# Attention with experts on eight cores: stages of 256 tokens, half of the shared stage behind the experts

## The edit

Attention becomes a software pipeline over eight stages of 256 tokens: while stage i is in its core (scores, numerator, state), TensorE does the QKV projections of stage i+1 and the output projection of stage i-1 between the core's steps; LayerNorms of stages i+2 and i-1 sit in the same order on VectorE. Buffers of a stage are doubled, and QK matmuls have 256 columns in place of 512. The prefix counts and slot arithmetic of the routing are spread between the products of the shared part's first quarter. Of the shared part, quarters 0 and 2 run ahead of the experts, 1 and 3 behind them, with ws1 and ws2 loaded a second time into the places that the last expert block gives up, and the transposed input of these quarters stored to DRAM and read back. The first expert's pieces are placed so that most can be loaded during the second early quarter. The scatter waits for steps of the shared part. The final mixing uses three buffers and runs beside the late quarters; tiles of late quarters take the shared result straight from PSUM. The zero fill of the experts' blocks waits for the first V projection.

The diff, cut to its core:

```diff
+EARLY = (0, 2)
+LATE = (1, 3)
+SHARED = EARLY + LATE
+PLACE = [28, 29, 30, 24, 25, 26, 27] + list(range(8, 24)) + list(range(8)) + list(range(31, 36))
...
-    xq = [sb(f"xq{i}", 4 * D, F32) for i in range(2)]
-    xnb = sb("xnb", 4 * D, BF16)
-    xn2b = sb("xn2b", 4 * D, BF16)
-    xnT = sb("xnT", NF * QT, BF16)
-    qk = sb("qk", 2 * NF * QT, BF16)
-    vA = sb("vA", 4 * 16 * 65, BF16)
+    xq = [sb(f"xq{i}", 2 * D, F32) for i in range(4)]
+    xnb = sb("xnb", 2 * D, BF16)
+    xn2b = sb("xn2b", 2 * D, BF16)
+    xnT = [sb(f"xnT{i}", NF * HT, BF16) for i in range(2)]
+    attnT = [sb(f"attnT{i}", NF * HT, BF16) for i in range(2)]
+    qk = [sb(f"qk{i}", 2 * NF * HT, BF16) for i in range(2)]
+    vA = [sb(f"vA{i}", 2 * 16 * 65, BF16) for i in range(2)]
+    ysb = sb("ysb", 2 * D, F32)
...
     ws1b = sb("ws1b", NSC * 2048, BF16)
+    xs = [sb(f"xs{i}", 4 * D, BF16) for i in range(2)]
+    sb("hole", 3 * 2048, BF16)
     ws2b = sb("ws2b", NSC * D, BF16)
...
+    def place(c, count=1):
+        return wexp[:, PLACE[c] * 2048:(PLACE[c] + count) * 2048]
+
+    fx = [place(28 + i).bitcast(F32) for i in range(3)]
+    xtL = place(16, 4)
+    sactL = wexp[:, 31 * 2048:35 * 2048]
+    sgaL = wexp[:, 35 * 2048:36 * 2048].bitcast(F32)
...
+        def project_qk(i, p):
+            h = i + 1
+            if not 0 <= h < NH:
+                return
+            b = filler_bank("qk", 8 * h + p)
+            m = p // 4
+            if h == 0 and p % 4 == 0:
+                t.wait_ge(s_wat[m], 64)
+            if p == 0:
+                t.wait_ge(s_tev, TRANSPOSE["xn", 2 * h + 1] + 1)
+            for u in range(2):
+                f = 2 * (p % 4) + u
                 for j in range(NF):
                     c0 = m * 8192 + j * D + f * 128
-                    i = t.matmul(bank[u % 2][:, :], watt[:, c0:c0 + 128], xnT[:, j * QT:(j + 1) * QT],
+                    z = t.matmul(b[:, u * HT:(u + 1) * HT], watt[:, c0:c0 + 128], xnT[h % 2][:, j * HT:(j + 1) * HT],
                                  start=(j == 0), stop=(j == NF - 1))
...
+            z.then_inc(s_pj, 1)
...
+        for i in range(-2, NH + 2):
+            core = 0 <= i < NH
+            if core:
+                keys_T(i, 0)
+                scores(i, 0, 0)
+                scores(i, 0, 1)
+            logits(i)
+            project_o(i, 0)
+            project_o(i, 1)
+            if core:
+                scores(i, 0, 2)
+                scores(i, 0, 3)
+            project_o(i, 2)
+            project_o(i, 3)
+            if core:
+                num_den(i, 0, 0)
+                num_den(i, 0, 1)
+            project_qk(i, 0)
+            project_qk(i, 1)
+            if core:
+                num_den(i, 0, 2)
+                num_den(i, 0, 3)
+                state(i, 0)
+            project_qk(i, 2)
+            project_qk(i, 3)
+            if core:
+                att_T(i, 0)
+                keys_T(i, 1)
+                scores(i, 1, 0)
+                scores(i, 1, 1)
+            project_qk(i, 4)
+            project_qk(i, 5)
+            if core:
+                scores(i, 1, 2)
+                scores(i, 1, 3)
+            project_qk(i, 6)
+            project_qk(i, 7)
+            if core:
+                num_den(i, 1, 0)
+                num_den(i, 1, 1)
+            project_v(i, 0)
+            project_v(i, 1)
+            if core:
+                num_den(i, 1, 2)
+                num_den(i, 1, 3)
+                state(i, 1)
+            project_v(i, 2)
+            project_v(i, 3)
+            if core:
+                att_T(i, 1)
+            if 0 <= i + 2 < NH:
+                for u in range(2):
+                    t.wait_ge(s_xn, 2 * (i + 2) + u + 1)
+                    transposed("xn", 2 * (i + 2) + u, lambda j: xnb[:, u * D + j * 128:u * D + (j + 1) * 128])
+            if 0 <= i - 1 < NH:
+                for u in range(2):
+                    t.wait_ge(s_xn2, 2 * (i - 1) + u + 1)
+                    transposed("xn2", 2 * (i - 1) + u, lambda j: xn2b[:, u * D + j * 128:u * D + (j + 1) * 128])
...
+        def shared_up(r, sc):
+            u = NSC * r + sc
+            late = SHARED[r] in LATE
+            if u == 0:
+                t.wait_ge(s_ws1, 16 * NSC)
+            if late:
+                if r == 2:
+                    t.wait_ge(s_wc[sc], 16 * (NB + 1))
+                t.wait_ge(s_xtl, 16)
+            if u >= 2:
+                t.wait_ge(s_sact, u - 1)
+            for ag in range(2):
+                for j in range(NF):
+                    c0 = (PLACE[sc] if late else sc) * 2048 + ag * 1024 + j * 128
+                    x0 = j * 2 * QT + (r - 2) * QT if late else j * T + SHARED[r] * QT
+                    i = t.matmul(bank[2 * (u % 2) + ag][:, :], (wexp if late else ws1b)[:, c0:c0 + 128],
+                                 (xtL if late else xn2T)[:, x0:x0 + QT],
+                                 start=(j == 0), stop=(j == NF - 1))
+            i.then_inc(s_sup, 1)
...
+        for r in range(2):
+            for sc in range(NSC):
+                shared_up(r, sc)
+                if r == 0 and sc == 3:
+                    prefix_counts()
+            shared_down(r)
...
+        for r in range(2, 4):
+            for sc in range(NSC):
+                shared_up(r, sc)
+            shared_down(r)
...
+        for i in range(-2, NH + 2):
+            core = 0 <= i < NH
+            if core:
+                mask(i, 0, 0)
+                mask(i, 0, 1)
+            add_br(i)
+            stats_x(i)
+            if core:
+                mask(i, 0, 2)
+                mask(i, 0, 3)
+            stats_y(i)
+            first_root(i)
+            if core:
+                divide(i, 0, 0)
+                divide(i, 0, 1)
+            elu(i, 0)
+            elu(i, 1)
+            if core:
+                divide(i, 0, 2)
+                divide(i, 0, 3)
+                add_state(i, 0)
+            elu(i, 2)
+            elu(i, 3)
+            first_reciprocal(i)
+            residual(i)
+            if core:
+                mask(i, 1, 0)
+                mask(i, 1, 1)
+            normalise_x(i)
+            elu(i, 4)
+            elu(i, 5)
+            second_root(i)
+            if core:
+                mask(i, 1, 2)
+                mask(i, 1, 3)
+            elu(i, 6)
+            elu(i, 7)
+            if core:
+                divide(i, 1, 0)
+                divide(i, 1, 1)
+                divide(i, 1, 2)
+                divide(i, 1, 3)
+                add_state(i, 1)
+            normalise_x1(i)
...
+        for r in range(2, 4):
+            for sc in range(NSC):
+                shared_product(r, sc)
+                n = 4 * SHARED[r - 2] + (sc - 4) // 3
+                if sc < 4:
+                    if sc == 0 and r == 3:
+                        mix_out(4 * SHARED[1] - 1)
+                elif (sc - 4) % 3 == 0:
+                    mix_rows(n)
+                elif (sc - 4) % 3 == 1:
+                    mix_stats(n)
+                else:
+                    mix_out(n)
+            for i4 in range(4):
+                n = 4 * SHARED[r] + i4
+                i = n % 3
+                for h in range(2):
+                    v.wait_ge(s_sdn, 8 * r + 2 * i4 + h + 1)
+                    if h == 0:
+                        v.wait_ge(s_out[i], turn(n - 3))
+                    v.tensor_tensor(fy[i][:, h * 512:h * 512 + 512], bank[4 + h][:, :], bs2[:, h * 512:h * 512 + 512],
+                                    ALU.add).then_inc(s_ysh, 1)
+                    if h == 0 and i4 > 0:
+                        mix_out(n - 1)
+                v.wait_ge(s_ysh, 8 * r + 2 * i4 + 2)
+                mix_rows(n)
+                mix_stats(n)
+        mix_out(NT - 1)
...
                 n = 4 * q + i
+                if n < 4:
+                    g.wait_ge(s_sup, 12 + n)
+                elif n < 8:
+                    g.wait_ge(s_sdn, 2 * (n - 3))
+                else:
+                    g.wait_ge(s_sup, NSC + n - 7)
                 for slot in (slot1, slot2):
                     g.indirect_dma_start(
                         out=xg, out_offset=bass.IndirectOffsetOnAxis(ap=slot[:, n:n + 1], axis=0),
                         in_=xs[q % 2][:, i * D:(i + 1) * D], in_offset=None).then_inc(s_scat[q % 2], 16)
...
         for s in range(NB):
             for c in range(NCH):
                 if s == 0:
-                    if c == 0:
-                        g.wait_ge(s_sup, NSC * NQ)
-                    elif c == NRC:
-                        g.wait_ge(s_sdn, 8 * NQ)
-                        g.wait_ge(s_yshst[0], 8 * NT)
-                        g.wait_ge(s_yshst[1], 8 * NT)
+                    if c == 3:
                         g.wait_ge(s_scat[0], 16 * 16)
                         g.wait_ge(s_scat[1], 16 * 16)
+                    elif 7 <= c <= 23:
+                        g.wait_ge(s_sup, NSC + min(c - 6, NSC))
+                        if c == 23:
+                            g.wait_ge(s_xts, 16)
```

(174 more changed lines are left out.)

821 lines of the change are left out of this document (459 added, 362 removed).

## The computation

```
x = x + LN(attn(LN(x)))
  attn: q,k,v = x@Wq.T, x@Wk.T, x@Wv.T (16 heads of 64); q,k = elu+1
        causal linear attention in chunks of 128 with a carried state S, z
        out = num/den + 1e-12, then @ Wo.T
x = x + LN(ffn(LN(x)))
  shared:  ys = geglu(x@Ws1 + bs1) @ Ws2 + bs2          1024 -> 2*2048 -> 1024
  router:  top 2 of 12 by x@Wr + br, softmax(/1.5)
  experts: geglu(x@We1[e] + be1[e]) @ We2[e] + be2[e]   1024 -> 2*3072 -> 1024
  out = ys + sum of the two experts' rows, weighted
```

## Where the time went without the edit

| | us |
|---|---|
| time, median of 3 runs (lowest, highest) | 3300.34 (3224.22, 3302.39) |
| profiled execution, its own time | 3226.74 |
| its span (slowest of 8 cores, core 3) | 3225.0 |
| span of the fastest core | 3101.4 |
| PE busy | 2541.0 (79%) |
| DVE busy | 839.6 (26%) |
| ACT busy | 557.4 (17%) |
| POOL busy | 1097.7 (34%) |

### One profiled run, no edit

How to read it: one execution, slowest core, us unless ns; L and a number is a source line. 1 busy time by engine, 2 the same in 40 slices (tenths; PEclk the granted TensorE clock), 3 DMA queues, 4 the chain that set the end, 5 groups by cost and what they waited for, 6 DMA issues and landing times.

```text
span 3225.0 us, 46654 instructions; the slowest of 8 cores (3101.4 to 3225.0 us)
## 1 busy us (share of the span) xinstructions
PE 2541.0 (79%) x17616; PEld 1674.4 (52%) x17616; DVE 839.6 (26%) x1640; ACT 557.4 (17%) x999; POOL 1097.7 (34%) x1136
## 2 busy tenths in 40 slices
PE   5676767559997199999999989999779999689700
PEld 2333333324443177666777656777547766466500
DVE  3445354422121022212222111222112212112256
ACT  2231313111110022211122111122112211111100
POOL 1000000030002255555555545555435555355011
PEclk9675858679998599999999999999999999999855
DMA  9410114370005929999996993239991179996266
GB/s 216 137 57 27 40 37 74 81 201 27 27 27 97 197 48 176 169 181 161 183 219 143 218 178 60 54 59 187 182 150 28 28 132 184 183 201 136 76 231 238
DMA packets 194678, 407.03 MB, mean 126 GB/s; under 512 B 89968, under 2 KB 90656, under 8 KB 194464
## 3 DMA queue, kind: packets, MB, share of 16 engines
q0 software_dynamic: 157792, 287.82, 51.0%
q1 hardware_dynamic: 36672, 116.24, 10.7%
HBM read 1137.20 MB, written 80.22 MB: 377 GB/s over the span
## 4 chain that ended last, share of the span: by engine, by line
PE 73%; DVE 7%; another core or an unknown queue 6%; DMA 6%; issue 4%; ACT 3%; POOL 0%; DVEq 0%; SPq 0%; ACTq 0%; POOLq 0%
PE b L423 34%; PE b L440 18%; PE b L385 6%; PE b L396 3%; PE b L244 2%; PE b L265 2%; PE b L345 2%; DVE t_st L538 2%; PE b L277 2%; DMA t_fx<-x1d 2%; DMA t_bi<-be,t_idxb 2%; PE b L310 1%; PE b L314 1%; DMA out<-t_fy 1%
## 5 line engine op out<-in xcount | busy, mean ns | idle before, releaser
L839 POOL DMA_INDIRECT t_wexp<-we,t_idxw x972 | 961.4, 989 | 1183.3 <-PE b L423 427.9
L423 PE MATMUL b<-t_xT,t_wexp 128*128 128x256 bf16 x10368 | 1185.6, 276 | 152.4 <-DVE t_act L750 66.6
L423 PEld LDWEIGHTS b<-t_xT,t_wexp 128*128 128x128 bf16 x10368 | 1016.6, 99 | 318.0 <-issue 188.0
L440 PE MATMUL b<-t_wexp,t_act 128*128 128x512 bf16 x2592 | 574.1, 381 | 40.5 <-DMA t_wexp<-we,t_idxw 40.4
L750 DVE SCALAR_TENSOR_TENSOR t_act<-b,t_bi,t_ga 128x256 bf16<-128x256 f32 x648 | 306.7, 483 | 1033.1 <-ACT t_ga L519 934.2
L519 ACT ACTIVATE t_ga<-b,t_bi 128x256 f32<-128x256 f32 x648 | 298.8, 473 | 1583.4 <-PE b L423 1126.4
L440 PEld LDWEIGHTS b<-t_wexp,t_act 128*128 128x128 bf16 x2592 | 250.9, 98 | 351.8 <-issue 63.4
L385 PE MATMUL b<-t_xn2T,t_ws1b 128*128 128x512 bf16 x1024 | 230.3, 388 | 24.9 <-issue 14.0
L758 DVE TENSOR_TENSOR t_yb<-b,t_b 128x512 f32<-128x512 f32 x108 | 67.1, 684 | 587.8 <-PE b L440 567.3
L783 POOL DMA_DIRECT2D t_ws1b<-ws x16 | 8.5, 547 | 592.9 <-PE b L265 523.2
L385 PEld LDWEIGHTS b<-t_xn2T,t_ws1b 128*128 128x128 bf16 x1024 | 101.7, 100 | 152.6 <-issue 37.6
(11 more groups left out here) (123 smaller groups left out, 1179.1 us busy)
## 6 DMA issues: line engine op xcount, KB each, us to landing
yg<-t_yb SPq DMA_DIRECT2D x27, 1024.0 KB
t_wexp<-we,t_idxw POOLq DMA_INDIRECT x972
xg<-t_xn2T SPq DMA_DIRECT2D x27, 512.0 KB, 37.1
t_xb<-xg SPq DMA_DIRECT2D x27, 512.0 KB
t_xq<-x SPq DMA_DIRECT2D x4, 2048.0 KB, 16.0
t_watt<-wat POOLq DMA_DIRECT2D x16, 512.0 KB, 47.0
x1d<-t_xq SPq DMA_DIRECT2D x4, 2048.0 KB, 7.5
t_ws1b<-ws POOLq DMA_DIRECT2D x16, 512.0 KB, 10.7
```

The costliest lines, as they stand in the source:

```text
L423: i = t.matmul(bank[u % 3][:, ag * B:(ag + 1) * B], wexp[:, c0:c0 + 128], xT[s % 2][:, j * B:(j + 1) * B], start=(j == 0), stop=(j == NF - 1))
L440: i = t.matmul(bank[4 + 2 * tt + h][:, :], act[:, sc * B + tt * 128:sc * B + (tt + 1) * 128], wexp[:, c0:c0 + 512], start=(sc == 0), stop= ...
L839: g.indirect_dma_start(out=wexp[:, c * 2048:(c + 1) * 2048], out_offset=None, in_=we, in_offset=bass.IndirectOffsetOnAxis(ap=idxw[:, s:s + ...
```

## On the chip

Faster: a run takes 11.3% less time than it did.

The change makes the kernel faster: 2876.14 us median of 10 runs (lowest 2850.02, highest 3159.83) against 3296.96 us for the kernel before (10 runs, 3224.22 to 3388.04). The ratio is 0.8866 with a 95% interval of 0.8813 to 0.8919. Some runs of both kernels, the profiled run of the changed kernel among them, have one die that is slower at a lower clock, and the ratio leaves them out. In that profiled run core 1 is the slowest, with 2900.3 us. Core 3, the slowest core of the kernel before and of most other runs of the changed kernel, took 2861.8 us in it, about as elsewhere (2847.9 to 2864.0 in most), so all that follows compares core 3 with core 3.

A forecast was written before the change was run, and what follows sets the result against it. Three of four phases' seams were taken to leave TensorE idle or slow. Savings of 155 + 20 + 70 + 150 = 395 us off 3227 gave about 2830, stated as 2850 us because some runs are longer, range 2760 to 2930.

The forecast's parts named there:

- the pipeline of attention: Attention and routing, 665 us before: projections between the core's steps bring it to 500 us plus 10 for routing, saving 155 us.
- The stage of 50 us: Attention pipeline: each of eight stages needs some 39 us of PE and 37 of DVE, taken as 50 us.
- 110 us for the start, the drain and the routing: Attention outside the eight stages: 100 us for first weight loads, first projections and drain, 10 for routing.
- Scatter paced: Shared part, 386 us for 339 busy: PE stalls where DMA is saturated; pacing the scatter gives back 20 us.
- The wait ahead of the experts: Between shared part and experts, 77 us: bias first and most pieces loaded early leave some 7 us, saving 70.
- the early loads keep the other stalls: Shared part: early weight loads keep the PE stalls that pacing the scatter, worth 20 us, does not remove.
- Experts untouched: Expert phase: its 1916 us are not touched by the change.
- 150 us saved at the end: After the experts PE idles 181 us; two shared quarters cover this but for 30 us, saving 150.
- slower late tiles and instruction stalls: End of the kernel: together with the last tile's mixing and store, these leave 30 us uncovered.
- its way to a slower kernel: Fixed order makes stages 110 us at half clock, reload starves the late half: near 3310 us; slower by over 2% 0.01.

## Review

### Why the prediction was right, and where a term was off

The time lay in the range (2850 predicted, 2760 to 2930; measured median 2876.14), and the change is faster as forecast, by a ratio of 0.8866. The forecast saving, 395 us, is 32 more than the 363.2 that core 3 shows between the two traces. Part of this nearness is luck: the attention came out 19 us and the scatter 8 us better than said, the end 43 us, the wait ahead of the experts 9 us and the experts 7 us worse. Step by step, on core 3:

**Main cause: the pipeline of attention, 173.8 of 363.2 us.** The prediction said 155 saved, since PE and DVE took turns and neither filled the 665 us. The first shared matmul moved from 654.2 to 480.4 us. With stages of 256 tokens and doubled buffers kept, but the core done by itself and the projections behind it, it came at 594.9: so 114.5 us are the projections between the core's steps, some 49 of them matmuls that run faster (PE busy 424.6 us at a granted clock of 0.79, then 375.3 at 0.92; the 256 of the output projection alone 67.7, then 58.1) and 64 waits. The other 59 are saved in that run too; in the kernel before TensorE stood 92.9 us, four times 23, for the residual and LayerNorms of a quarter, and in that run this wait is 26.6 us. That the 59 come from there is read from the waits, and no run shows it alone. The mechanism was right. The stage of 50 us was nearly right too: measured are 52, against 78 for as many tokens before. What was sized too large is the rest, 110 us for the start, the drain and the routing; of the 480.4 us, eight stages of 52.3 leave 62. And one reading was off: 429 us busy times the mean clock of 0.73 isn't the work at full clock, as that mean counts the idle time, which shows 0.5 (the 1.2 GHz level of the full 2.4). The same product is 307 us for the 654 us before, 335 with the projections bunched and 345 with the change, for matmuls of the same columns.

**Scatter paced: 20 us predicted, about 28 measured.** With all four quarters ahead of the experts and the rest of the change kept, the shared part took 367.7 us where it took 395.8. The gain lies at its start: the up products of the first quarter took 67 us in that run, 65 in the changed kernel and 91 before. Before, beside the scatter, four of ScalarE's Gelus began 7.9, 18.6, 20.5 and 7.2 us after the end of the matmuls that they read; with the change none of that quarter begins more than 5 us after them. It is a gain of the cores that had the stall; on core 5 these products took 61 us before and 65 after, and the whole shared part 345.3 us before and 347.4 in that run. No run undoes the pacing alone.

**The wait ahead of the experts: 70 predicted, 61.2 measured, and part of it paid elsewhere.** With the loads put back behind the early half this wait was 53.5 us longer, which is nearly all of it; the bias row first and the rest of the change are worth the other 8. The prediction had said that the early loads keep the other stalls, and on core 3 they do: with the loads put back the early half was 26.8 us shorter. The early load is worth some 27 to 37 us net on core 3, as the early half itself varies by 10 us between runs. On core 5 it costs nothing (177.7 us with the loads, 177.9 without).

The prediction took these stalls for TensorE standing still where DMA is saturated. The largest, 20.98 us in the chain, is a late signal: TensorE had ended two up products (16 matmuls each, which a Gelu then reads) by 616.1 us, and ScalarE and GpSimd, which both wait for its semaphore, went on only at 632.5 and 633.2. Full DMA engines go with it but do not suffice. In 620 to 640 us TensorE did 16 matmuls on core 3 beside the loads (DMA share 1.04), 81 there without them (share 0.00), and 84 on core 5 beside them (1.03). What held the signal is not shown. The Trainium skill, "Runtime: NRT & Kernel Launch", section "Instruction fetch mechanics", says that instructions are fetched in blocks of 16 KiB, 256 instructions each. The trace agrees on the size (154 packets with 2.52 MB on one instruction queue, 16.4 KB each), but a late block does not explain this wait: its engines waited for a semaphore, and no instruction packet is recorded on core 3 from 617 to 663 us.

**Experts untouched: +7.0 us.** The runs differ by as much on core 3 (1870.6 to 1884.9 us in this stretch). On core 5 it is +19.3 us, and 1.6 with the second load of the shared weights left out, so there the reload seems to slow the last blocks too.

**The term that was off: 150 us saved at the end.** The prediction took the 181 us of idle TensorE as covered by two shared quarters but for 30 us. With all quarters put back ahead of the experts the kernel took 2948.85 us: moving half behind them is worth 84 us, and the new mixing loop with three buffers another 23.5 (183.9 to 160.4 us), 107.5 together in place of 150. Behind the last expert matmul 240.5 us remain. Of these 172 are the work of two quarters (twice the 86 us that a quarter took on core 5 before, where nothing stalled) and 30 were foreseen; 68 are lost, and the runs name them.

- 19.8 us are the second load of the shared weights. With it left out the stretch took 220.7 us (on core 5 57 less). Its 24 pieces use the DMA engines while the last expert rows are stored and gathered; the store took 13.33 us with it and 4.12 without, the gather 21.34 and 9.65. VectorE meets the first mixing step in its fixed order between two products, waits there for the gathered rows, and the products and TensorE wait with it.
- 25.7 us are the root in the mixing. With Sqrt replaced by Identity as well, the stretch took 195.0 us. Each root among the Gelus makes ScalarE load another table and load the Gelu's again, 1.28 us each, 19 loads in all, and three up products with a tile took 12.25 us where three without the loads take 10.4. The Trainium skill, "ScalarE: Activation LUTs", section "What ACT_TABLE_LOAD costs", has 1283 ns for the load and about 1380 ns of drain besides. The trace agrees on the load, 1.28 us, and shows no such drain: the second load of a pair begins 0.03 us or less after the root, and both loads and the root take 2.9 us. That this saving would be the same with the reload in place is not shown.
- The last 23 us (195.0 against 172) are 14.5 us behind the last matmul, in which the last tile is mixed, and 8.5 in the matmuls before it, which run with tiles beside them.

The prediction had named "slower late tiles and instruction stalls" for its 30 us. It missed the root, and named the second load only in its way to a slower kernel, at no price in the sum.

Moving the first four tiles' mixing away from the wait did not help in the time (ratio 0.8858): the wait went, but with a tile to every two products instead of three the next quarter's up products took 99.0 us in place of 73.7, 11.59 us a tile. That the table changes set these 11.59 us is likely by what they cost elsewhere (25.7 us), and no run shows that order without them.

### What to carry to other kernels

Putting independent matmuls between the steps of a ping-pong with VectorE pays twice: the waits are filled, and the granted clock rises, so also the old matmuls get shorter; compare the length of a stage, as a mean clock over a stretch with idle time tells neither the work nor the speed of the busy part. When epilogue work is moved beside a matmul phase, list what each engine must do in its fixed order: here one DMA wait (19.8 us) and the changes of ScalarE's table (25.7 us) between the products became time of TensorE. Before moving a load earlier, look at what it meets there; here a third to a half of the wait saved was paid back as stalls on the slowest core, and nothing on another.

### What the runs showed of the hardware

A signal of TensorE can reach the other engines late while the DMA engines are full. On core 3 ScalarE and GpSimd went on at 632.5 and 633.2 us, although the product that they waited for had ended at 611.6, and TensorE did 16 matmuls in 20 us against 81 with the DMA engines empty. What causes it is open, and full DMA engines alone don't: core 5 did 84 matmuls at the same DMA share. Cores are hit unequally before the change too: there the first shared quarter's up products took 91 us on core 3 and 61 on core 5 of the same run. The same matmul work took 375.3 us busy or 424.6 only by the order in which it was issued, at granted clocks of 0.92 and 0.79. And ScalarE loads a table in 1.28 us whichever way it changes, with no gap of over 0.03 us between the root and the load behind it.
